# DLRM forward pass: early stages reordered by arrival, dense part of the first top layer made ahead, five weight pieces' remainders from SBUF

### Which function is being tuned?

```python
dense_out = _mlp(dense, [bw0, bw1, bw2], [bb0, bb1, bb2])            # 13 -> 512 -> 256 -> 128
sparse_embeds = emb_tables[jnp.arange(26)[None, :], sparse]          # 26 tables, 12500 x 128
features = jnp.concatenate([dense_out[:, None, :], sparse_embeds], axis=1)
inter = jnp.einsum('bnd,bmd->bnm', features, features)               # 27 x 27 dot products of a sample
interacted = inter[:, _TRIU[0], _TRIU[1]]                            # the 351 of the upper triangle
concat = jnp.concatenate([dense_out, interacted], axis=-1)           # 128 + 351
out = _mlp(concat, [tw0, tw1, tw2, tw3, tw4], [tb0, tb1, tb2, tb3, tb4])   # 1024, 1024, 512, 256, 1
```

### What does the change do?

- `stages()` has another order throughout. The bottom layers are taken in halves between the first weight pieces; stage 3 is no longer split into GL and GH (SPLIT is (1,)).
- ZD: the dense part of the first top layer (row block 0 of its weights) of tiles 1 to 3 is made in the early stages, six times three matmuls of 512 columns into PSUM, and copied to the new tile zD by ScalarE or VectorE. Z of layer 0 adds zD when it takes a tile's product, and that product starts at block 1. Dhi and Dlo then live only early.
- R: the remainders of pieces 12 to 16 are taken by VectorE as raw minus high part from SBUF, without the two matmuls.
- FT has one buffer where there were two, and the ring of gathers 19 slots.
- The move of the low products (five DMAs a stage, all issued by SyncE) is shared in stages 3, 5 and 7: three by SyncE, two by ScalarE. The load of `wide` (the biases, 1 MB) is issued after the moves of stage 1 and not ahead of the late pieces.
- The last tile's M3 starts with a one-row matmul that adds the bias, its products are made in three portions (MP), and the bias add of VectorE is left out there.

The core of the diff:

```diff
-SPLIT = (1, 3)
-RING = 20
+SPLIT = (1,)
+RING = 19
 TBUFS = 4
-FTBUFS = 2
...
+VIA_PSUM = 12
...
     def w(*pieces):
-        return [("W", p, n) for p in pieces for n in range(2)]
+        return [("W" if p < VIA_PSUM else "R", p, n) for p in pieces for n in range(2)]
...
-    order = [("BT",), ("B0", 0), ("B0", 1), ("B0", 2), ("B0", 3), *cast(0, 1), ("B1", 0), *w(0), *cast(2, 3),
-             ("B1", 1), *w(1), *cast(4), ("F", 0, 0), ("B2",), *w(2), ("D0", 0), ("D0", 1), ("F", 0, 1), *cast(5), *w(3),
-             ("DS",), *w(4), ("F", 0, 2), *cast(6), ("F", 0, 3), *w(5), *gram("G", 0), *cast(7), ("EL", 0), ("EX", 0, 0),
-             ("EX", 0, 1), ("F", 1, 0), *cast(8), *w(6), ("F", 1, 1), ("X", 0), *w(7), *cast(9), *gram("GL", 1), ("EL", 1),
-             *cast(10), *w(8), ("M", 0, 0, 0, 0, 1), ("F", 1, 2), *w(9), ("F", 1, 3), ("M", 0, 0, 1, 0, 1),
-             *gram("GH", 1), ("EX", 1, 0), ("EX", 1, 1), ("X", 1), *cast(11), *w(10),
-             *cast(12, 13)]
+    def zd(k, n):
+        return [("ZD", k, n)]
+
+    order = [("BT",), ("B0", 0), ("B0", 1), ("B0", 2), ("B0", 3), ("B1", 0, 0, 2), *cast(0), *w(0), ("B1", 0, 2, 4),
+             *cast(1, 2), *w(1), ("G2", 0), ("B1", 1, 0, 2), *w(2), *cast(3), ("B1", 1, 2, 4), *w(3),
+             *cast(4), ("G2", 1), ("F", 0, 0), *w(4), ("B2", 0, 1), *cast(5), ("F", 0, 1), *w(5), ("B2", 1, 2), *cast(6), ("BD",),
+             ("D0", 0), *w(6), ("F", 0, 2), ("DS",), *cast(7), *w(7), ("F", 0, 3), *cast(8), *w(8), *gram("G", 0),
+             *cast(9, 10), ("EL", 0), ("F", 1, 0), ("EX", 0, 0), ("EX", 0, 1), *w(9), ("D0", 1), ("F", 1, 1),
+             *w(10), *cast(11), *gram("GL", 1), ("EL", 1), *w(11), *zd(1, 0), ("F", 1, 2), *zd(2, 0), ("F", 1, 3),
+             ("X", 0), *zd(1, 1), *gram("GH", 1), *cast(12), ("EX", 1, 0), ("EX", 1, 1), *zd(3, 0),
+             ("M", 0, 0, 0, 0, 1), ("M", 0, 0, 1, 0, 1), ("X", 1), *zd(2, 1), *zd(3, 1), *cast(13)]
...
-        order += m(0, 0, 1, 4) + z(0, 0) + before(("A", k - 1, 2, 0), ("L", k - 1, 2, 0)) + m(0, 1, 0 if k else 1, 3)
+        order += m(0, 0, 1, 4) + (f(0, 1) if k == 1 else []) + z(0, 0) + before(("A", k - 1, 2, 0), ("L", k - 1, 2, 0)) + m(0, 1, 1, 3)
...
         if k == 0:
-            order += w(11) + f(0, 0) + m(1, 0, 0, 2) + turn(0, 1) + cast(14) + lo(0, 1) + f(0, 1) + m(1, 0, 2, 4) + d(0)
-            order += w(12) + m(1, 1, 0, 4) + cast(15) + f(0, 2) + w(13) + f(0, 3) + m(1, 0, 4, 6) + grams("G", 0)
-            order += m(1, 0, 6, 8) + z(1, 0) + w(14) + f(1, 0) + m(1, 1, 4, 5) + turn(1, 0) + e("EL", 0) + m(1, 1, 5, 8)
-            order += lo(1, 0) + e("EX", 0, 0) + z(1, 1) + e("EX", 0, 1) + cast(16) + d(1) + w(15) + f(1, 1) + m(2, 0, 0, 1)
-            order += turn(1, 1) + m(2, 0, 1, 4) + lo(1, 1) + e("X", 0) + grams("GL", 1) + e("EL", 1) + w(16) + f(1, 2)
-            order += f(1, 3) + m(2, 0, 4, 5) + grams("GH", 1) + m(2, 0, 5, 8) + e("EX", 1, 0) + e("EX", 1, 1) + e("X", 1)
-            order += z(2, 0) + [("M", k + 1, 0, 0, 0, 1)] + [("F", 4, 0), ("F", 4, 1)]
+            order += f(0, 0) + f(0, 1) + w(12) + m(1, 0, 0, 2) + turn(0, 1) + cast(14) + lo(0, 1) + f(0, 2) + d(0) + w(13)
+            order += m(1, 0, 2, 4) + cast(15) + f(0, 3) + w(14) + m(1, 1, 0, 1) + cast(16) + g("G", 0) + e("EL", 0)
+            order += m(1, 1, 1, 4) + e("EX", 0, 0) + e("EX", 0, 1) + d(1) + w(15) + f(1, 0) + m(1, 0, 4, 7) + w(16)
+            order += m(1, 0, 7, 8) + f(1, 1) + z(1, 0) + m(1, 1, 4, 6) + turn(1, 0) + lo(1, 0) + m(1, 1, 6, 8) + z(1, 1)
+            order += f(1, 2) + m(2, 0, 0, 1) + turn(1, 1) + f(1, 3) + m(2, 0, 1, 2) + lo(1, 1) + g("G", 1) + e("X", 0)
+            order += m(2, 0, 2, 8) + e("EL", 1) + e("LM", 1) + e("EX", 1, 0) + e("EX", 1, 1) + z(2, 0) + [("F", 4, 0)]
+            order += e("X", 1)
         elif more:
             order += f(0, 2) + f(0, 3) + m(1, 0, 0, 2) + turn(0, 1) + lo(0, 1) + [("Y", k - 1)] + m(1, 0, 2, 4)
-            order += grams("G", 0) + e("EL", 0) + m(1, 1, 0, 4) + e("EX", 0, 0) + e("EX", 0, 1) + d(1) + f(1, 0) + f(1, 1)
-            order += m(1, 0, 4, 8) + z(1, 0) + f(1, 2) + f(1, 3) + m(1, 1, 4, 5) + turn(1, 0) + lo(1, 0) + e("X", 0)
-            order += m(1, 1, 5, 6) + grams("G", 1) + m(1, 1, 6, 8) + e("EL", 1) + z(1, 1) + m(2, 0, 0, 1) + e("EX", 1, 0)
-            order += turn(1, 1) + m(2, 0, 1, 4) + lo(1, 1) + e("EX", 1, 1)
-            if k + 2 < TILES:
-                order += [("F", 2 * k + 4, 0), ("F", 2 * k + 4, 1)]
-            order += m(2, 0, 4, 8) + e("X", 1) + z(2, 0) + [("M", k + 1, 0, 0, 0, 1)]
+            order += g("G", 0) + e("EL", 0) + m(1, 1, 0, 4) + e("EX", 0, 0) + e("EX", 0, 1) + d(1) + f(1, 0) + f(1, 1)
+            order += m(1, 0, 4, 8) + z(1, 0) + m(1, 1, 4, 6) + turn(1, 0) + e("X", 0) + lo(1, 0) + f(1, 2)
+            order += m(1, 1, 6, 7) + f(1, 3) + m(1, 1, 7, 8) + z(1, 1) + g("G", 1) + m(2, 0, 0, 1) + e("EL", 1) + turn(1, 1)
+            order += lo(1, 1) + e("LM", 1) + m(2, 0, 1, 4) + e("EX", 1, 0) + e("EX", 1, 1) + m(2, 0, 4, 8)
+            order += ([("F", 2 * k + 4, 0), ("F", 2 * k + 4, 1)] if k + 2 < TILES else []) + e("X", 1) + z(2, 0)
         else:
-            order += m(1, 0, 0, 2) + turn(0, 1) + lo(0, 1) + [("Y", k - 1)] + m(1, 0, 2, 4) + m(1, 1, 0, 4)
-            order += m(1, 0, 4, 8) + z(1, 0) + m(1, 1, 4, 6) + turn(1, 0) + lo(1, 0) + m(1, 1, 6, 8) + z(1, 1)
-            order += m(2, 0, 0, 2) + turn(1, 1) + lo(1, 1) + m(2, 0, 2, 4) + m(2, 1, 0, 4) + m(2, 0, 4, 8) + z(2, 0)
-            order += m(2, 1, 4, 6) + turn(2, 0) + lo(2, 0) + m(2, 1, 6, 8) + z(2, 1) + turn(2, 1) + lo(2, 1)
-            order += [("M3", k), ("Y", k)]
+            order += m(1, 0, 0, 2) + turn(0, 1) + lo(0, 1) + [("Y", k - 1)] + m(1, 0, 2, 4) + m(1, 1, 0, 1)
+            order += m(1, 0, 4, 8) + z(1, 0) + m(1, 1, 1, 4) + turn(1, 0) + lo(1, 0) + m(1, 1, 4, 8) + z(1, 1)
+            order += m(2, 0, 0, 3) + turn(1, 1) + lo(1, 1) + m(2, 0, 3, 4) + m(2, 1, 0, 4) + m(2, 0, 4, 8) + z(2, 0) + m(2, 1, 4, 6) + turn(2, 0) + m(2, 1, 6, 8)
+            order += z(2, 1) + lo(2, 0) + [("M3", k)] + turn(2, 1) + [("MP", 0)] + [("MP", 1)] + lo(2, 1) + [("MP", 2), ("Y", k)]
...
-        FT = sb("FT", [P, FTBUFS, SUB, FEATURES], F32)
+        FT = sb("FT", [P, SUB, FEATURES], F32)
+        zD = sb("zD", [P, TILES - 1, 2, BANK], F32)
         D = sb("D", [P, BANK], F32)
-        Dhi = sb("Dhi", [P, BANK], F32R)
-        Dlo = sb("Dlo", [P, BANK], F32R)
...
+            g2 = sb("g2", [P, 2, BANK], F32, early)
+
+            sb("unused", [P, (5 * 4096 - 19696) // 4], F32, early)
             g1 = sb("g1", [P, 4, BANK], F32, early)
...
+            Dhi = sb("Dhi", [P, BANK], F32R, early)
+            Dlo = sb("Dlo", [P, BANK], F32R, early)
...
+                for q in range(SP_MOVES if s in SHARED else 4):
+                    move_rows(sp, s, q)
+                if s not in SHARED:
+                    move_last(sp, s)
...
-            sp.dma_start(wide[:, :], wide_row.partition_broadcast(P)).then_inc(wide_loaded, 16)
-
-            sp.wait_ge(bottom_product, 8)
+                load_piece(sp, p)
+
+            sp.wait_ge(idx_step, 3)
             sp.wait_ge(bottom_out, 8)
...
+                if s == 1:
+                    sp.dma_start(wide[:, :], wide_row.partition_broadcast(P)).then_inc(wide_loaded, 16)
...
-                if j >= 2 and t0 == 0:
+                if j >= 2 and t0 == first_kt(k, layer):
...
+                elif s[0] == "ZD":
+                    _, k, n = s
+                    pe.wait_ge(d_split, 1)
+                    pe.wait_ge(w_lo_made, 2)
+                    ps, full = t_bank(s)
+                    at = slice(BANK * n, BANK * n + BANK)
+                    hi, lo = Dhi[:, P * k:P * k + P], Dlo[:, P * k:P * k + P]
+                    for i, (a, b) in enumerate(((hi, whi[0]), (hi, wlo[0]), (lo, whi[0]))):
+                        last = nc.tensor.matmul(ps[:, :], a, b[:, 0, at], start=(i == 0), stop=(i == 2))
+                    last.then_inc(full, 1)
                 elif s[0] == "F":
...
                     pe.wait_ge(w_lo_made, 2 * (FIRST_PIECE[3] + 1))
-                    for t in range(4):
-                        n = t // 2 if s[1] == TILES - 1 else 0
-                        pe.wait_ge(h_split, L_JOB["L", s[1], 2, n] + 1)
-                        for i, (a, b) in enumerate(((hhi[2], whi[3]), (hhi[2], wlo[3]), (hlo[2], whi[3]))):
-                            last = nc.tensor.matmul(ps[:, 0:M3_N], a[:, t, :], b[:, 0, M3_N * t:M3_N * (t + 1)],
-                                                    start=(t == 0 and i == 0), stop=(t == 3 and i == 2))
-                    last.then_inc(full, 1)
+                    if s[1] == TILES - 1:
+
+                        pe.wait_ge(wide_loaded, 16)
+                        pe.wait_ge(ones_made, 2)
+                        nc.tensor.matmul(ps[:, 0:M3_N], D[0:1, 0:P], wide[0:1, W_B3:W_B3 + M3_N],
+                                         start=True, stop=False)
+                    else:
```

(120 more changed lines are left out.)

31 lines of the change are left out of this document (18 added, 13 removed).

### What did one profiled run look like?

One profiled execution on the slowest core, in us unless ns is written; L12 is line 12 of the kernel. 1 busy time (PEld: TensorE's weight loads), 2 busy tenths in 40 slices (PEclk: granted clock), 3 DMA queues, 4 the chain that ended last, 5 costly groups with the idle time before them and its releaser, 6 DMA issues.

```text
span 189.9 us, 4880 instructions
## 1 busy us (share of the span) xinstructions
PE 166.5 (88%) x1982; PEld 127.9 (67%) x1982; DVE 89.4 (47%) x230; ACT 73.4 (39%) x167; POOL 100.1 (53%) x112
## 2 busy tenths in 40 slices
PE   1899964687389999996999999999999999999982
PEld 1445542354268878874888787788888788888881
DVE  4203788056435534972723735733382663331423
ACT  2647758450452612940622444612263531110210
POOL 4777777777777777777777777777100000000000
PEclk9999988576859999999999999999999999999999
DMA  4999999933222222332222232222100000000000
GB/s 95 320 368 393 387 386 363 311 76 62 49 59 55 54 55 47 60 64 63 49 50 58 59 59 54 57 55 57 29 6 4 5 10 0 0 0 0 3 0 0
DMA packets 9556, 18.15 MB, mean 96 GB/s; under 512 B 3864, under 2 KB 5144, under 8 KB 9407
## 3 DMA queue, kind: packets, MB, share of 16 engines
q1 hardware_dynamic: 5918, 11.00, 16.5%
q0 software_dynamic: 3328, 6.82, 16.3%
q10 hardware_dynamic: 288, 0.03, 0.1%
HBM read 17.60 MB, written 0.00 MB: 93 GB/s over the span
## 4 chain that ended last, share of the span: by engine, by line
PE 80%; DVE 8%; DMA 4%; issue 4%; SPq 2%; ACT 1%; DVEq 0%
PE psO L471 48%; PE psG L442 9%; PE psG L501 5%; PE psT L481 5%; PE psT L419 5%; DMA X<-low 3%; PE psT L517 3%; PE psT L534 3%; DVE wlo L617 3%; SPq L351 2%; DMA sp_idx<-in_sparse 1%; DVE X L575 1%; DVE z L665 1%; PE psO L508 1%; PE psG L495 1%
## 5 line engine op out<-in xcount | busy, mean ns | idle before, releaser
L392 POOL DMA_INDIRECT emb<-in_tables,rows x104 | 98.9, 951 | 33.1 <-issue 30.5
L471 PE MATMUL psO<-whi,hhi 128*128 128x512 f32 (+1 forms) x104 | 41.8, 402 | 0.1
L471 PE MATMUL psO<-whi,hlo 128*128 128x512 f32 (+1 forms) x104 | 39.0, 375 | 0.0
L471 PE MATMUL psO<-wlo,hhi 128*128 128x512 f32 (+1 forms) x104 | 39.0, 375 | 0.0
L725 ACT ACTIVATE hhi<-psT 128x512 fp32r<-128x512 f32 (+1 forms) x21 | 12.1, 578 | 49.2 <-PE psT L481 49.2
L617 DVE TENSOR_TENSOR wlo<-raw,psT 128x512 fp32r<-128x512 f32 x34 | 21.7, 681 | 15.3 <-PE psT L517 15.1
L671 DVE SCALAR_TENSOR_TENSOR hlo<-psT,hhi 128x512 fp32r<-128x512 f32 (+1 forms) x21 | 14.0, 666 | 24.8 <-ACT hhi L725 24.8
L546 ACT COPY FT<-psT 128x512 f32<-128x512 f32 x24 | 14.6, 626 | 24.2 <-PE psT L419 24.1
L442 PEld LDWEIGHTS psG<-FT 128*26 128x26 f32 (+1 forms) x1280 | 15.4, 108 | 10.4 <-issue 8.2
L442 PE MATMUL psG<-FT 128*26 128x26 f32 (+2 forms) x1280 | 18.7, 193 | 4.0 <-issue 1.7
L419 PE MATMUL psT<-ident,emb 128*128 128x128 f32 x104 | 17.2, 287 | 5.6 <-DMA emb<-in_tables,rows 5.3
(11 more groups left out here) (65 smaller groups left out, 163.5 us busy)
## 6 DMA issues: line engine op xcount, KB each, us to landing
raw<-in_tw SPq DMA_DIRECT2D x17, 512.0 KB, 12.7
emb<-in_tables,rows POOLq DMA_INDIRECT x104, 2.8
wide<-in_wide_row SPq DMA_DIRECT2D x1, 1024.0 KB
b<-in_bw SPq DMA_DIRECT2D x1, 512.0 KB, 3.7
b<-in_bw SPq DMA_DIRECT2D x1, 128.0 KB, 3.6
X<-low SPq DMA_DIRECT2D x8, 10.5 KB
X<-low SPq DMA_DIRECT2D x8, 8.2 KB
X<-low SPq DMA_DIRECT2D x8, 6.0 KB
```

What stands on the lines that cost most here:

```text
L392: nc.gpsimd.indirect_dma_start(out=emb[:, n % RING, :], out_offset=None, in_=tables, in_offset=bass.IndirectOffsetOnAxis(ap=rows[:, n:n + ...
L471: last = nc.tensor.matmul(ps, a, b, start=(t == 0 and i == 0), stop=(last_t and i == 2))
```

### What were the times without the change?

| | |
|---|---|
| time, median of 3 runs | 191.72 us (190.31 to 194.16) |
| the profiled execution's own time | 191.79 us |
| its span | 189.9 us |
| TensorE busy | 166.5 us, 88% |
| VectorE, ScalarE busy | 89.4 us (47%), 73.4 us (39%) |
| GpSimd busy | 100.1 us, 53% |
| mean granted TensorE clock | 0.946 |
| TensorE's share of the chain that ended last | 80% |

### Faster or slower?

The edit saved 6.3% of the run time.

| | before | after |
|---|---|---|
| median of 4 runs | 192.94 us (190.31 to 195.31) | 179.44 us (178.15 to 180.88) |
| ratio, 95% interval | | 0.9372 (0.9239 to 0.9504) |
| the profiled execution's own time | 191.79 us | 180.88 us |
| its span | 189.9 us | 178.8 us |
| its mean granted clock | 0.946 | 0.962 |

Between the medians the change makes the kernel 13.5 us faster. Some executions of either kernel run slower, at a lower granted clock; the ratio and its interval leave them out, and by it the gain is 12.0 us (means of 191.0 and 179.0 us), while every median here is over all executions. The two profiled executions are 10.9 us apart. That is less than the medians because the one of before is 1.2 us under its median and the one of after 1.4 us over its own.

The account below looks back on a forecast made before the run. TensorE was taken to set the end from 53 us on. Savings of 12.3 us, against a 1 us later tile start and 2 us of new waits, gave net about 9.5 us: 182.2 us, range 178.0 to 188.5.

Parts of the forecast that it names:

- the two losses of 1 and 2 us: Counted against the gain: tiles starting 1 us later after 20 more early matmuls, and 2 us of new waits over three tiles.
- That TensorE sets the end from 53 us on, and work taken from there counts: TensorE is busy almost without a gap from 53 us; matmuls removed there or moved into early gaps shorten the kernel.
- The remainders, 2.8 us for twelve matmuls at 0.23: Late part: the remainders' 12 matmuls of pieces 11 to 16 go from it, 2.8 us less.
- Stage 3's gram, 4.5 us: Split gram cost 2.30 and 3.6 us with 0.9 us idle; unsplit 1.73; about 5 us less, 4.5 counted.
- The dense part, 4.1 us less in the tiles for 1 us later at their start: Making it ahead takes 18 matmuls out of the tiles, 4.1 us; the tiles may start 1 us later.
- The tiles may start 1 us later: Early part gets 20 more matmuls, 4.6 to 9 us, into 11.5 us of gaps, so tiles may start 1 us later.
- Two us of new waits over three tiles: Gram's end to X's split estimated at 6.2 us, covered by 4.5 to 7 us of matmuls: 2 us of waits.
- The strongest way to the other side: Half-clock early matmuls in gaps not free, 6 us later start; single FT buffer, 7 us of waits: 193 us.
- The gathers come just in time and don't bind yet: Gathers, one each 1.25 us to 133.2 us, arrive just in time for the last stage without binding.
- The tail, 0.9 us: Last tile loses a bias add and half of its final matmuls after the last split: 0.9 us.

### Why was the prediction right, and where its terms were off?

Forecast were 182.2 us in 178.0 to 188.5, faster with 0.88. Measured were 179.44 us, a ratio of 0.9372 (0.9239 to 0.9504). The direction was right, and so was the path for what was taken out of the tiles. The gain came out larger: 9.5 us were forecast (the terms give 12.3 - 1 - 2 = 9.3), and measured were 13.5 between the medians, 12.0 by the ratio and 10.9 between the two profiled executions. That the time fell into the range is in part luck. The three parts that relieve the tiles were counted at 11.4 us, 8.4 after the two losses of 1 and 2 us, and are worth 6.0; the new early order and the later load of the biases were counted at nothing and bring about as much. The two errors offset each other.

**The main cause** is that TensorE has less to do in the tiles and stands less ahead of them; each is about half of the gain. The final product of tile 0 (its M3) starts at 92.42 us instead of 99.85, which is 7.4 of the 10.9 us. The three parts that relieve the tiles (the remainders from SBUF, the dense part made ahead, stage 3's gram in one piece) are worth 6.0 us: with all three undone the changed kernel took 185.45 us instead of 179.44. The rest does not need them: 8.0 us against the kernel before as measured beside that run (193.46 us), 6.3 us between the profiled executions. Of this rest one cause is shown by a run. Moving the 1 MB load of the biases behind the low moves, alone on the kernel before, gave 2.6 us (ratio 0.9866, 0.9807 to 0.9924). The new tail is 1.1 us in the trace; no run has it alone.

Step by step:

- **That TensorE sets the end from 53 us on, and work taken from there counts**: right. Putting the ten matmuls of the remainders back alone cost 1.6 us between the medians and 1.75 us in the trace. But it was half of the matter: about half of the gain comes from ahead of 53 us or from edits that the sum did not have.
- **The remainders, 2.8 us for twelve matmuls at 0.23**: counted somewhat high. Ten of them showed 1.6 to 1.75 us (1.0 if each kernel is set against the one before measured beside it) where ten times 0.23 is 2.3.
- **Stage 3's gram, 4.5 us**: the gram itself went from 6.8 us (2.30 + 3.58 + a wait of 0.93) to 2.6, so 4.2, and 1.15 us of the 2.6 is a hole that no releaser explains (1.73 us were expected for the gram). Putting the split back alone cost 3.4 us, less than 4.2, since the split also lets the low moves start sooner: the wait ahead of tile 1 was then 0.76 us instead of 2.06.
- **The dense part, 4.1 us less in the tiles for 1 us later at their start**: the early cost was far too low. Undone alone it cost 2.1 us between the medians and 0.3 us between two single executions, and the tiles then started at 48.54 us instead of 51.86. So it costs 3.3 us early, not 1. From the start of the tiles to the last y it saves 3.6 us in the profiles, near the 4.1, and part of that is clock: without it six of the products behind the start ran at 0.43 us each, with it none did. In turn eight of the dense products themselves ran at 0.43 us.
- **"The tiles may start 1 us later"** was the term that was mis-sized. They started 1.06 us earlier, with 20 matmuls more ahead of them. The prediction took the early gaps as given. It left out that the change also removes one: in the kernel before VectorE stood 6.58 us for the low moves of stage 0, in front of the weight remainders whose PSUM banks TensorE needed, and TensorE stood 1.6 us for these. With the bias load alone moved, that wait fell to 3.74 us and the first X product (the first matmul that reads X, the operand of the tiles' first layer) came at 49.97 us instead of 52.92. With X's split alone moved behind the remainders it came at 50.13 us, for 1.4 us of time. With both, 49.95 us: at the start of the tiles it is one wait, seen from two sides. (The time with both, 1.4 us less between medians of few executions, is too uncertain to add to that.) With both put back in the changed kernel it took 181.12 us, 1.7 more than the changed kernel, 0.2 more in the profiles. TensorE then stood 2.05 us for the remainders and the gram of stage 1 started 3.4 us later, but the tiles only 1.1 us, since all products in between ran at the higher clock and the holes inside the gram were smaller. Another part of the early gaps went without a run of its own: TensorE's waits for gathered rows fell from 5.3 to 2.7 us, and were 3.3 us with the three parts undone.
- **The clock** was not in the sum. In the kernel before, the first ten products on X came at 0.43 us apart, at a granted clock of 0.50, behind a wait of 2.30 us in which TensorE had nothing to do; in the changed kernel they came at 0.23 us from the first, at 1.00. Ten times 0.20 is 2.0 us gained behind the start of the tiles. The Trainium skill, in "TensorE: Matmul & The Clock Gate", Part 1, has two states of TensorE's clock, 1.2 and 2.4 GHz, set by how busy the engine has been; the granted 0.50 and 1.00, with spacings of 0.43 and 0.23 us for 512 columns, agree with these two levels. The same thing took 1.8 us back at 85 us: nine products behind the wait of 2.06 us ran at 0.43 us. These two nearly cancel, but they are not all of the clock: eight dense products ahead of the tiles ran at 0.43 us as well, and over 10 to 53 us the granted clock rose from 0.81 to 0.88. No run isolates what that is worth.
- **Two us of new waits over three tiles**: 2.06 us, but all ahead of tile 1, none ahead of tiles 2 and 3. From the gram's end at 78.3 us to the end of X's split at 85.05 it took 6.7 us where 6.2 were estimated. The moves shared between two queues were issued in 2.5 us instead of 4.0. The Trainium skill, in "Trainium Kernel Development and Optimization", Key Constraints, says that issuing from several engines only saves the issue time; the trace has that saving, 1.5 us. It also has the price: ScalarE's copies into X began 2.6 us after VectorE's, once its own two issues were done, and the last wait ahead of the split was for them.
- **The strongest way to the other side**, early matmuls at half clock in gaps that aren't free, and a single FT buffer that makes TensorE wait in each stage, for 193 us: the first half was in part so (eight dense products at 0.43 us, and the dense part cost 3.3 us early), the second didn't happen; those waits came to 0.3 us.
- **The gathers come just in time and don't bind yet**: right. TensorE's three waits for gathered rows (2.7 us) are all at 33 to 35 us, ahead of the tiles.
- **The tail, 0.9 us**: the time from the third M3 to the last value of y went from 24.08 to 22.95 us, 1.1 less.

What stays open: of the 6.3 to 8.0 us that don't need the three parts, 2.6 are shown by the bias load alone, and 1.1 lie in the tail by the trace. The other 2.6 to 4.3 us have no run. The bottom layers in halves, the single FT buffer, the shared moves and the rest of the new order were never changed by themselves. Between the profiles the kernel with only the bias load moved and the one with the three parts undone are 2.6 us apart (183.97 and 181.38 at the last y), of which 1.1 lie behind the third M3 and the rest in steps of 0.3 to 0.5 us in each tile. That is argued from milestones, not isolated by a run. Between the profiled executions the gain without the three parts is 6.3 us (187.65 and 181.38), all of it in these steps and in the 3.7 us that the bias load alone brought there (187.65 and 183.97). The 1.7 us up to 8.0 are within what single executions differ by: the kernel before was granted a mean clock of 0.917 to 0.955 in its executions, the changed one 0.961 to 0.981.

### What carries over to other kernels?

Before pricing what a change adds to a stretch with gaps, look at what makes each gap, on every in-order engine that frees a buffer there. A wait of VectorE on a small DMA can be TensorE's gap, and a large load that nobody needs yet, issued ahead of small moves, can be what the DMA waits for. Work moved into such a gap costs early and pays later, and the next products can run at another clock; weigh both. Edits that shorten the same gap don't add up: measure them singly and together. And when the time lands in the forecast's range, still check each term: here one group of edits was counted too high and another at nothing.

### What did the runs show of the hardware that was not expected?

- The granted clock fell after waits of about 2 us. In the changed kernel it was 1.00 from 78 to 83 us, TensorE stood 2.06 us, and it was 0.52 from 85.2 to 88.5 us and 1.00 from 89 us on; nine products took 1.8 us longer for it. In the kernel before it was 1.00 from 49.8 to 50.4 us, TensorE stood 2.30 us up to 52.9 us, and it was 0.50 from 53 to 57 us.
- A high busy time doesn't say which clock was granted. In the 16 us from 40 to 56 us TensorE was busy for 14.3 us at a clock of 0.64 without the dense part and for 14.1 us at 0.86 with it.
- In the changed kernel 1.15 us in the middle of stage 3's gram and 1.75 us in that of stage 1 are idle with no releaser. All ten kernels have such a hole near the end of the same gram of stage 1, of 0.47 us (X's split moved alone) to 1.92 us (the remainders undone). No run isolates their cause. In the changed kernel the 128 small matmuls of stage 1's gram are all in the trace, 112 ahead of the hole and 16 behind it, so it is no gap in the record.
- With one load of 1 MB no longer ahead of them on the queue, the small moves landed 3.3 us earlier (VectorE's cast, which waits for them, starts at 36.8 instead of 40.1 us), though they were issued only 0.4 us earlier (the last at 33.22 instead of 33.67 us).
